# Two LayerNorms between wide and narrow attention done by halves beside the last projected rows, and the background ticks of that stage regrouped

### What does this kernel compute?

```python
h = _layernorm(x) * (1 + cb) + sb
x = x + gb * ffn(h)                                       # layer 0
...
h = _layernorm(x) * (1 + ca) + sa                         # layer 1, norm n2
x = x + ga * wide_attention(h)                            # 16 heads of 64; vals @ W_out + b_out
h = _layernorm(x) * (1 + cb) + sb                         # norm n3, then scale and shift: Z
# inside the second block of layer 1
h = h + attention(layernorm(h, ln1_w), ...)               # norm n4, narrow attention, 16 heads of 16
h = h + moe_mlp(layernorm(h, ln2_w), ...)                 # norm n5, experts
x = x + gb * h
```

### What does the change do?

The weights of the 12 points of "prep" become 5 at point 0, none at 1 to 7, then 7, 2, 2, 3. Point 0 now stands ahead of the first projected row on each engine. Point 8 stands on TensorE and ScalarE behind the first half (c = 0) of the narrow projection, on VectorE ahead of it as before. With the rounding, 5 ticks run ahead of the rows, 7 at point 8, and 2, 2, 3 at the last three.

VectorE no longer makes all of n3, then all of Z, then all of n4. Rows 0 to 3 (half 0) are centred and scaled by `bc[:, 4]` ahead of the add of row 5, and multiplied by rstd, shifted and measured for n4 ahead of the add of row 6; half 1 follows after the last row. Z is made with two `scalar_tensor_tensor` a row instead of a `tensor_scalar` and two `tensor_tensor`. Half 0 of Z goes into another place (`Z_half`), as the attention output still lies in the first half of Z, and ScalarE copies it to Z later. GpSimd takes the rstd of n3 and n4 in turns by halves.

```diff
+            if name == "prep":
+                weight = [5, 0, 0, 0, 0, 0, 0, 0, 7, 2, 2, 3]
...
+        Z_half = cut(4096, N).rearrange("p (t d) -> p t d", d=D)
...
 # TensorE, project_narrow
                         mm.then_inc(s["pn"], 1)
-                    at("prep", 9 + c)
+                    at("prep", 8 + c)
...
 # TensorE, project
                     mm.then_inc(s["y"], 1)
-                    if end:
-                        at("prep", t)
...
 # TensorE, end of wide
                 spread(b * 8 + 7)
+                at("prep", 0)
                 pe.wait_ge(s["nm"], b * 8 + 8)
...
                 norm("n4", b)
-                at("prep", 8)
                 project_narrow(2, b, "n4", at)
...
 # ScalarE, project_narrow
                         act.activation(part[:, 4 * c + 2 * x, :], full[:, q, :], ACT.Copy).then_inc(s["hn"], 1)
+                    if c == 0:
+                        at("prep", 8)
...
 # ScalarE, the batch
                 wide(b, at)
-                for t in range(NT):
-                    at("prep", t)
+                at("prep", 0)
                 norm("n4", b, lnw[:, 0, :], None)
-                at("prep", 8)
+                act.wait_ge(a1["y"], b * NT + NT)
+                act.activation(Z[:, 0:4, :], Z_half, ACT.Copy).then_inc(s_z, 1)
                 project_narrow(2, b, at)
...
 # VectorE
+            def centred(b, dst, h):
+                for t in range(4 * h, 4 * h + 4):
+                    ch.mark(v.scalar_tensor_tensor(out=dst[:, t - 4 * h, :], in0=X[:, t, :], scalar=mv[:, t, 0:1],
+                                                   in1=bc[:, 4, :], op0=ALU.subtract, op1=ALU.mult))
+            def modulated(b, dst, h):
+                ch.need(ch.n)
+                v.wait_ge(ln["n3"]["rs"], b * 2 + h + 1)
+                at0 = ch.n
+                for t in range(4 * h, 4 * h + 4):
+                    ch.mark(v.scalar_tensor_tensor(out=dst[:, t - 4 * h, :], in0=dst[:, t - 4 * h, :],
+                                                   scalar=rstd[:, t:t + 1], in1=bc[:, 3, :], op0=ALU.mult,
+                                                   op1=ALU.add))
+                for t in range(4 * h, 4 * h + 4):
+                    ch.need(at0 + t - 4 * h + 1)
+                    ch.mark(v.bn_stats(st[:, t, :], dst[:, t - 4 * h, :]))
+                for t in range(4 * h, 4 * h + 4):
+                    ch.need(at0 + t - 4 * h + 5)
+                    ch.mark(v.bn_aggr(mv[:, t, :], st[:, t, :]))
+                variance("n4", h)
+            def normal_again(b, src, h):
+                v.wait_ge(ln["n4"]["rs"], b * 2 + h + 1)
+                for t in range(4 * h, 4 * h + 4):
+                    v.tensor_scalar(xn[:, t, :], src[:, t - 4 * h, :], mv[:, t, 0:1], rstd[:, t:t + 1],
+                                    ALU.subtract, ALU.mult).then_inc(ln["n4"]["xn"], 1)
+            def project_wide(b):
+                for t in range(NT):
+                    norm_on_the_way("n3", t, a1["x"], b, X)
+                    if t == 5:
+                        centred(b, Z_half, 0)
+                    if t == 6:
+                        modulated(b, Z_half, 0)
+                    add_row(b, a1, t, X, bo_bc[:, 1, :], bc[:, 2, :])
+                normal_again(b, Z_half, 0)
+                v.wait_ge(a1["x"], b * NT + NT)
+                stats(NT - 1, X)
+                variance("n3", 1)
+                centred(b, Z[:, 4:8, :], 1)
+                modulated(b, Z[:, 4:8, :], 1)
+                normal_again(b, Z[:, 4:8, :], 1)
...
 # VectorE, the batch
                 wide(b, at)
-                project(b, a1, X, bo_bc[:, 1, :], bc[:, 2, :], "n3", True, at)
-                v.wait_ge(ln["n3"]["xn"], b * NT + NT)
-                for t in range(NT):
-                    n = ch.mark(v.tensor_tensor(Z[:, t, :], xn[:, t, :], bc[:, 4, :], ALU.mult))
-                ch.need(n)
-                for t in range(NT):
-                    n = ch.mark(v.tensor_tensor(Z[:, t, :], Z[:, t, :], bc[:, 3, :], ALU.add))
-                ch.need(n)
-                norm("n4", b, Z)
+                at("prep", 0)
+                project_wide(b)
                 at("prep", 8)
                 project_narrow(2, b, vall2, at)
...
                 flip(b, at)
-                project(b, a2, Z, None, None, "n5", False, at)
+                v.wait_ge(s_z, b + 1)
+                project(b, a2, Z, None, None, "n5")
...
 # GpSimd
                 wide(b, at)
-                for t in range(NT):
-                    at("prep", t)
-                norm("n3", b)
-                norm("n4", b)
+                at("prep", 0)
+                for h in range(2):
+                    half_norm("n3", b, h)
+                    half_norm("n4", b, h)
                 for i in range(8, 12):
                     at("prep", i)
```

### Where does the old version spend its time?

One profiled execution on the slowest core, in us unless ns is written; L12 is line 12 of the kernel. 1 busy time (PEld: TensorE's weight loads), 2 busy tenths in 40 slices (PEclk: granted clock), 3 DMA queues, 4 the chain that ended last, 5 costly groups with the idle time before them and its releaser, 6 DMA issues. The chain is left out here.

```text
span 5968.3 us, 83328 instructions
## 1 busy us (share of the span) xinstructions
PE 4526.2 (76%) x30341; PEld 2886.9 (48%) x30341; DVE 4103.4 (69%) x8455; ACT 2762.3 (46%) x6047; POOL 1903.4 (32%) x1563
## 2 busy tenths in 40 slices
PE   4444578988677778888777678989777686999776
PEld 2333345656434454666533454656533453666334
DVE  5999957877786757778787656877788555222630
ACT  2334324666253633666345451666445360554333
POOL 2555512444322521443333430434333331000001
PEclk7666689999787889999888788999988798999888
DMA  3000001000201120000221121000031101000312
GB/s 123 11 11 25 1 22 25 18 13 15 52 17 71 45 90 21 14 15 10 48 32 63 42 65 58 13 13 13 15 62 37 62 28 49 17 10 10 63 62 72
DMA packets 113333, 213.59 MB, mean 36 GB/s; under 512 B 25728, under 2 KB 70632, under 8 KB 109552
## 3 DMA queue, kind: packets, MB, share of 16 engines
q1 hardware_dynamic: 104736, 190.94, 11.7%
q0 software_dynamic: 6144, 16.79, 0.9%
q10 hardware_dynamic: 2048, 0.53, 0.0%
HBM read 154.38 MB, written 49.73 MB: 34 GB/s over the span
## 5 line engine op out<-in xcount | busy, mean ns | idle before, releaser
L1492 DVE MAX8 vals<-work 128x8 f32<-128x128 f32 (+7 forms) x1536 | 1080.2, 743 | 0.4
L1866 POOL TENSOR_SCALAR keep<-ssb,vals 128x128 bf16<-128x128 f32 (+7 forms) x512 | 875.3, 1721 | 0.0
L469 PE MATMUL ring<-ident,pr 128*128 128x128 f32 x2304 | 475.9, 325 | 436.8 <-POOL pr L1871 361.4
L1853 POOL TENSOR_TENSOR pool_step<-ones 128x2 f32<-128x2 f32 x256 | 49.6, 194 | 2325.8 <-DVE vals L1492 2317.2
L1506 DVE MATCH_REPLACE8 work<-vals,work 128x128 f32<-128x128 f32 (+7 forms) x1024 | 750.8, 739 | 0.0
L576 PE MATMUL pA<-SC 128*128 128x512 f32 (+3 forms) x1536 | 623.5, 515 | 105.7 <-ACT SC L1204 53.4
L1871 POOL TENSOR_TENSOR pr<-keep,pr 128x128 f32<-128x128 bf16 (+7 forms) x512 | 647.1, 1284 | 1.2 <-ACT pr L1137 1.2
L469 PEld LDWEIGHTS ring<-ident,pr 128*128 128x128 f32 x2304 | 320.3, 165 | 602.4 <-POOL pr L1871 386.5
L1492 DVE MAX8 vals<-ssb 128x8 f32<-128x128 f32 (+7 forms) x512 | 363.0, 750 | 331.2 <-ACT ssb L1131 315.3
L1621 DVE TENSOR_REDUCE nmax<-pA 128x1 f32<-128x1024 f32 (+7 forms) x512 | 384.6, 751 | 297.3 <-PE pA L577 286.3
L1143 ACT ACTIVATE prT<-ring 128x512 f32<-128x512 f32 (+1 forms) x768 | 382.1, 500 | 419.9 <-PE ring L469 418.2
(11 more groups left out here) (225 smaller groups left out, 8263.9 us busy)
## 6 DMA issues: line engine op xcount, KB each, us to landing
SC<-in_w SPq DMA_DIRECT2D x64, 512.0 KB, 7.0
stage<-parts SPq DMA_DIRECT2D x384, 64.0 KB, 2.4
parts<-SC SPq DMA_DIRECT2D x72, 256.0 KB, 4.2
SC<-parts SPq DMA_DIRECT2D x144, 128.0 KB, 7.7
SC<-in_wqkv SPq DMA_DIRECT2D x32, 384.0 KB, 3.0
rows_out<-SC SPq DMA_DIRECT2D x92, 128.0 KB, 1.7
SC<-rows_in SPq DMA_DIRECT2D x20, 512.0 KB, 3.9
SC<-in_ffn_we SPq DMA_DIRECT2D x4, 2048.0 KB, 10.1
```

Source lines behind the costliest of these rows:

```text
L469: mm = pe.transpose(r[:, blk % 4 * P:blk % 4 * P + P], pr0[:, p % 2, blk * P:blk * P + P], ident[:, :])
L1492: m = v.max(vals0[:, y, i, 8 * n:8 * n + 8], src[:, lo:hi])
L1866: pool.tensor_scalar(keep0[:, lo:hi], ssb0[:, p % 2, lo:hi], vals0[:, p % 2, i, TOPK - 1:TOPK], None, ALU.is_ge).then_inc(s["k"], 1)
```

### How fast was the old version?

| | |
|---|---|
| time, median of 3 runs | 5967.7 us (5962.17 to 5971.76) |
| the profiled execution: its time, its span | 5970.14 us, 5968.3 us |
| TensorE busy | 4526.2 us (76%) |
| VectorE busy | 4103.4 us (69%) |
| ScalarE busy | 2762.3 us (46%) |
| GpSimd busy | 1903.4 us (32%) |
| mean granted TensorE clock | 0.862 |

### What did the forecast say?

VectorE was taken to set the pace among ticked rows, the serial norms after the last row. Three batches at 14 us plus 5.5 us gave 47 us, shaded to 44: 5924 us, range 5904 to 5946.

### Did it help?

New time over old: 0.9952, so close to no change.

The changed kernel took 5938.28 us (median of 5 runs, 5934.78 to 5939.81) against 5966.09 us (5 runs, 5962.17 to 5971.76): ratio 0.9952, 95% interval 0.9937 to 0.9967. The profiled execution spans 5937.8 us.

What follows compares the result with a forecast made beforehand.

Steps and rivals of the forecast that it cites:

- Batch 3, the norms alone: Batch 3, last projected row to last normed row: 21.3 us before, shortened by 5.5 us through the norms.
- removed waits for GpSimd's rstd: Behind the last row: some 1.7 us of VectorE's waits for GpSimd's rstd go away.
- a delay of the last adds: Rows on VectorE: half 0's norm work delays the last adds by perhaps 2 us.
- The 27.2 us that it gives for the eight rows: TensorE in batch 3: the eight rows take 27.2 us where no tick interrupts them.
- The slow last normalisation: End of the norms in batch 3: the last four normalisations took 4.70 us and stay long there.
- The norms in the ticking batches: Batches 0 to 2, without ticks among the rows: the norms take off the same 5.5 us as in batch 3.
- Up to the first subtractions: Batch 0: last normed row near 1534, 20 us earlier; subtractions some 19 us behind the norms, leaving about 14 us.
- The step that failed: Batches 0 to 2, end of the stage: about 14 us net arrives in each of three batches.
- The six microseconds that it did subtract: VectorE's seventh tick at point 8 needs late scores: subtractions 19 us behind the norms, not 13.5; about 6 us lost.
- the 44 us of the forecast: Whole kernel: 47 us gained, shaded to 44 for ticks that stall TensorE in the middle of the projection.
- its way to a slower kernel: Point 8: seven ticks interlock, costing 20 us a batch; first row 4 us late; near 5980 us; slower at 0.03.

Runs made afterwards that it cites:

- six ticks at point 8: Six and three ticks at points 8 and 9 on every engine, not seven and two, atop ScalarE's moved point 9: 5936.84 us, 0.9947 of the kernel before.

### Why was the prediction right in direction and too high in size?

In this part, "the stage" runs from the first projected row of a batch to the first scores of its narrow attention; "ticks" are pieces of background work of the next batch, which batches 0 to 2 have and batch 3 has not; the "first" and "second subtractions" are VectorE's two pairs on the two halves of the narrow projection, which TensorE computes and ScalarE evicts.

**The main cause of the outcome.** The kernel became faster by 28.6 us (ratio 0.9952, 0.9937 to 0.9967) mainly because the chain of norms behind the last projected row is shorter: with the norms by halves alone, and all ticks left between the rows, it was 18.5 us faster (0.9969, 0.9956 to 0.9981). The moved ticks alone gave 7.8 us (0.9987, 0.9976 to 0.9997). The two intervals overlap slightly, so that the norms gave more is likely and not certain. Both together bring the start of the narrow projection forward by 24.1 us in batch 0 (42.2 instead of 66.3 us behind the first row), but only 10.4 us arrive at the end of the stage: some 6 us are lost at one wait of ScalarE's, the rest mostly ahead of and in TensorE's second half of that projection.

**Batch 3, the norms alone: right in direction and slightly low, with terms that cancelled.** The prediction had 5.5 us: 5.9 from removed operations and 1.7 from removed waits for GpSimd's rstd, less 2 for a delay of the last adds. The stage fell from 79.8 to 73.0 us, 6.8, and the last normed row came 6.5 us earlier. Nearly all of it is work: from the end of the last row's matmuls to the last normed row VectorE was busy for 19.8 us before and for 13.4 after. No wait was removed: VectorE waited 1.12 us for an rstd there before and after alike. The last add started 0.5 us behind TensorE's last matmul, and not 2. That the sum came out near is in part luck. (The 27.2 us that it gives for the eight rows are 126 of their 128 matmuls; all took 27.9 us. Nothing rests on it.) The slow last normalisation stayed, as forecast: four `tensor_scalar` took 4.70 us in batch 3, where GpSimd's memset of 3.51 us runs beside them, and 1.38 us in batch 0, where none does. The Trainium skill, GPSIMD Engine Reference, section 1 (Specifications), says that GpSimd's SBUF interfaces are shared with VectorE, with contention for VectorE instructions in a 2-port mode or with two SBUF inputs. The trace agrees in that VectorE's instructions take longer beside GpSimd's, 4.70 against 1.38 us; which mode they ran in, no run here shows.

**The norms in the ticking batches: slightly low as well.** The prediction took off the same 5.5 us there, with no ticks between the rows. With the ticks moved, the norms bring the start of the narrow projection from 48.9 to 42.2 us behind the first row, 6.7 us, and shorten the stage by 5.5 to 7.0 us. With the ticks still between the rows they gave only 1.3, 3.3 and 3.4 us, because the work for rows 0 to 3, now done between the adds, goes to a VectorE that is busy there. So the two parts of the change help each other.

**Up to the first subtractions: right, in part by luck.** It forecast the last normed row at about 1534 instead of 1554.9 and the first subtractions about 14 us earlier. Measured: 1534.5, and 1554.20 instead of 1568.40, 14.2 us earlier. Two misses cancelled in it: the first row came 2.2 us later (1495.12 instead of 1492.94), since TensorE does its five ticks in front of it, which the sum did not have; and from the first row to the last normed one it took 39.4 us instead of the 40.5 forecast.

**The step that failed: that all of what is gained at the first subtractions arrives at the end of the stage.** The prediction's sum has no term for the way from there to the narrow attention, 17.4 us in the kernel before. It became 23.4 us in batch 0 and 24.3 in batches 1 and 2. Of the 14.2 us, 8.2 were left at the first scores (1577.60 instead of 1585.85). The reason is the order on ScalarE: at point 9 (one of the places in the foreground's order where background ticks run) it waited 4.57 us for value matmuls that TensorE does only behind the second half of the projection, then did the copy and two exponentials of 1.4 us together, and only then evicted that half. With ScalarE's ticks of point 9 moved behind the second half, and nothing else, the stage was shorter by another 4.7 to 6.0 us a batch and the kernel took 0.9926 (0.9913 to 0.9939) of the time before, 44 us less. The forecast had missed this wait, 17 us over the three batches. The Trainium skill, PSUM — Partial Sum Buffer, section "Engine vs sequencer instructions", says that ScalarE's queue is strict FIFO; the trace agrees, since the first eviction, whose matmuls are the first half of the 8.02 us from 1552.05 on and so were done nearly 8 us before, stood behind the waiting copy until 1563.82.

**The six microseconds that it did subtract stand at the wrong place.** It charged 6 us for VectorE's seventh tick at point 8, the place behind the first half on the other engines, because that tick waits for scores. The tick does hold the first subtractions back by 6.2 us. But in the kernel with ScalarE's point 9 moved, with that tick put behind the first subtractions on VectorE alone, the second subtractions came at 67.0 instead of 67.2 us and the kernel took 0.9925 instead of 0.9926: there it costs nothing. What holds the second subtractions is TensorE's second half, which starts 57 us behind the first row in either kernel. That the kernel with ScalarE's point 9 moved gained just the 44 us of the forecast is therefore partly a coincidence: 6 us were taken off for the wrong engine, while TensorE lost more.

**What TensorE lost, and what stays open.** In that kernel 9.0 of the 24.1 us won at the start of the narrow projection of batch 0 are still lost. They stand in TensorE's rows: before, both halves took 14.0 us in one piece; there they took 8.88 and 8.24 us with 5.9 us between them. The gap holds TensorE's ticks and a wait of 3.77 us for a copy of ScalarE's. The halves are longer by the clock: it is granted at 0.50 at the start of each (the last section has the windows of the changed kernel, where they took 8.65 and 8.02 us). The prediction named both, ring banks that wait for ScalarE and a clock that falls in the new gap, in its way to a slower kernel, and had no term for the clock in its sum. No run took away the gap or the low clock, so what each is worth in the time is not measured. The difference of ticks alone plus norms alone (26.3 us) to both together (28.6 us) is smaller than the intervals.

### What carries over to other kernels?

In a background schedule that is fixed on each engine, look for every piece that waits for a piece on another engine, and for the foreground work that stands ahead of that other piece. Here ScalarE's copy stood ahead of its eviction of the second half and waited for matmuls that TensorE does behind that half: 5 to 6 us a batch. With six ticks at point 8 TensorE's matmuls waited for a copy that ScalarE does behind its work on the second half: 6 us the other way, though the tick had been moved on all engines alike. Moving one tick on VectorE alone cost nothing. An earlier start of one engine is a gain only after the next hand-over has been read too: follow the milestones (first row, normed, first and second subtractions, first scores) through to the end of the stage before adding a term to the sum. Work that is moved under other work pays only where the engine has room: the same norms shortened the stage by 5.5 to 7.0 us between rows without ticks and by 1.3 to 3.4 us between rows with them.

### What did the runs show of the hardware?

The first row starts 2.2 us later in the changed kernel, but VectorE gets it only 0.8 us later (1498.88 instead of 1498.08), because TensorE's first twelve matmuls took 2.86 us instead of 4.24. Before the change TensorE stood idle for 5.7 us ahead of them; now five ticks run there. The windows around that start follow, before (idle, first and next rows) and after (ticks, first rows). A line has the window and its length, the busy time and number of instructions of TensorE, its weight loads, VectorE, ScalarE and GpSimd, and then the granted clock, the DMA share and the GB/s. Before:

```profile
1487.20:1492.90 5.70, 0.00 (x0) 0.00 (x0) 0.00 (x0) 2.69 (x5) 2.34 (x1) 0.95 0.01 1
1492.90:1495.00 2.10, 2.06 (x5) 1.70 (x6) 0.00 (x0) 0.00 (x0) 0.00 (x0) 0.50 0.00 0
1495.00:1497.20 2.20, 2.20 (x10) 1.86 (x9) 0.00 (x0) 0.00 (x0) 0.00 (x0) 0.82 0.00 0
```

After:

```profile
1490.30:1495.10 4.80, 4.22 (x78) 2.99 (x78) 3.71 (x6) 3.90 (x9) 3.82 (x4) 1.00 0.01 3
1495.10:1498.00 2.90, 2.90 (x17) 2.57 (x14) 0.40 (x1) 0.00 (x0) 2.90 (x3) 1.00 0.00 0
```

The clock was granted at 0.50 (1.2 GHz) for the first 2 us behind the idle stretch, and at 1.00 (2.4 GHz) where the ticks had run. So background work in a gap of TensorE gave back 1.4 of the 2.2 us that it cost there. In batches 1 and 2 the twelve matmuls took 5.31 and 5.38 us before and 2.86 after, so all of the 2.3 and 2.5 us came back.

The other way round, the change opened gaps ahead of both halves of the narrow projection. Before, a tick's matmuls ran between the transposes and the projection, and the clock was granted at 1.00 when the projection started. After, no tick runs there, and it was at 0.50 at the start of the first half and again, behind the gap, at that of the second. The transposes and the first half before:

```profile
1553.50:1557.20 3.70, 3.70 (x18) 3.37 (x20) 3.68 (x10) 2.06 (x3) 0.00 (x0) 0.50 0.00 0
1559.30:1566.30 7.00, 7.00 (x17) 3.17 (x18) 0.00 (x0) 2.73 (x4) 0.00 (x0) 1.00 0.00 0
```

The start and the rest of the first half, and the start of the second half, after:

```profile
1537.30:1540.60 3.30, 3.30 (x4) 1.50 (x5) 3.30 (x9) 0.88 (x1) 0.00 (x0) 0.53 0.00 0
1540.60:1546.00 5.40, 5.40 (x16) 2.40 (x15) 2.21 (x3) 1.05 (x2) 3.11 (x3) 1.00 0.01 2
1552.00:1554.10 2.10, 2.10 (x5) 1.05 (x4) 1.42 (x2) 0.80 (x3) 0.26 (x1) 0.52 1.12 181
```

The halves took 8.65 and 8.02 us in batch 0 and about 9.5 and 8.6 in batches 1 and 2, against 14.0 us for both before: 2.7 to 4.1 us a batch.

Batch 3 shows the slow start of the rows without any tick: in three kernels its stage takes 1.6 to 1.9 us more than in its like (81.4 for 79.8, 74.9 for 73.0), and the eight rows alone 29.6 instead of 27.9 us. In the kernel with six ticks the first twelve matmuls of batch 3 took 4.54 us, in the changed kernel 2.86; what made the idle stretch ahead of them end in the lower clock in one and not in the other, the runs do not show.
